# A decoder layer with a mixture of experts: new orders of the attention jobs, of the totals and of the choice count, and one spread product for eight

## The chip, the cores and the metric

The kernel runs on one core of a Trainium2 chip. The metric is the device time of one execution in microseconds: 1090.24 us, the median of three (1089.75 to 1091.65).

A core has five engines with a queue of instructions each, run in order: TensorE (PE, matrix products and transposes, writing to eight banks of PSUM), VectorE (DVE), ScalarE (ACT), GpSimd (POOL), and SyncE (SP), which here only starts transfers. Engines wait for each other by semaphores. PSUM is the accumulation memory, SBUF the working memory.

## The reference

32 rows of 128 tokens with 256 features go through one decoder layer. All arithmetic is float32.

```python
x = _layernorm(x + _L0_attn_ref(x, Wq, bq, Wk, bk, Wv, bv, Wo, bo))        # 16 heads of 16
x = _layernorm(x + _L0_xattn_ref(ctx, ctx, x, Wk, Wv, bv, Wq, bq, Wo, bo)) # one head of 256
x = _layernorm(x + _L0_ffn_ref(x, ...))

def _L0_ffn_ref(X, ...):
    h = rmsnorm(X, norm1_w)
    ...                                    # a second self-attention, 16 heads of 16
    X = X + ctx @ wo
    h2 = rmsnorm(X, norm2_w).reshape(B * S, d)
    probs = jax.nn.softmax(h2 @ router_w, axis=-1)
    topw, topi = jax.lax.top_k(probs, 2)   # 2 of 8 experts for each token
    topw = jax.nn.softmax(topw, axis=-1)
    combine = jnp.sum(jax.nn.one_hot(topi, 8) * topw[..., None], axis=1)
    shared = swiglu(h2, sh_gate, sh_up, sh_down)
    eout = ...                             # swiglu of every expert, width 512
    return X + shared + jnp.einsum('etd,te->td', eout, combine)
```

## The kernel before

Each float32 product is computed as three products of split operands: a high part, rounded (names with `hi`, made by ScalarE), and the rest (names with `lo`, made by VectorE or GpSimd).

**Phase A** (0 to 582 us in the trace) does everything up to the router's logits, for 16 pairs of batch rows. The work of a pair is cut into some ninety named jobs. `SCHEDULE` has one list of (job, lag) for each engine. `in_order` runs through iterations `it` and, in each, through the list, and emits the job for pair `it - lag` where there is one:

```python
return [(job, it - lag) for it in range(PAIRS + MAX_LAG) for job, lag in SCHEDULE[engine] if 0 <= it - lag < PAIRS]
```

So several pairs are in work at once, and each engine's queue repeats with a period of one pair. A job waits for those jobs of other engines that write what it reads. `BANK` says in which PSUM banks a job of TensorE writes. It waits there too, for the reader (`LAST_READ`) of whatever used the bank before:

```python
for other, its_pair in had_bank[job, pair]:
    after(pe, LAST_READ[other], its_pair)
```

Names that the change and the prediction speak of, with the line in the kernel before. The first self-attention: `qk1`, `v1` (L384, projections of x), `s1_0`, `s1_1` (L457, scores of two halves), `max1`, `sub1` (VectorE), `exp1` (ScalarE, L607), `den1` (VectorE, L819 and L821), `t1` (L463, transposes of p), `o1` on TensorE and its reader `o1e` (VectorE, L827, p<-psum,rden). `turn_x1`, then `x1_lo` (L772), lead to the cross-attention, whose value rows are `vo`, `voe` (L849). The second self-attention, on h: `norm_h` (ScalarE, L657, h_in), `turn_h` (TensorE, L405), `h_hi` (ScalarE, L664), `h_lo` (VectorE, L874), `q3`, `k3`, `v3` (L384), scores `s3_0`, `s3_1` (L525), row maxima `max3` (L881 and the copies L887), `tm_0`, `tm_1` (TensorE, L531, transposes of neg_max), scores again transposed `s3t` (L539), `exp3` (ScalarE, L693), `pv3_0`, `pv3_1` (L549), `pvc_0`, `pvc_1` (ScalarE, three copies each, L702 to L705), `e3_0`, `e3_1` (VectorE, L906), `r3_0`, `r3_1` (VectorE, L912 and L913), `o3e` (GpSimd), `out3` (L384), `x3` (L920). The router: `turn_h2`, `logits`, `lgc` (ScalarE), `turn_lg` (L567), `lge` (VectorE, L924).

**Phase B** (582 to 1090 us) is the MoE part. VectorE picks each token's two experts (to L1582), TensorE counts the choices with two matmuls (L1364, L1365, `count_choices`), VectorE makes places of the counts, compares them with all blocks (`hits`, L1667) and places (`lefts`, L1672), GpSimd multiplies `hits` by the token's number (`spread`, L1882), and TensorE turns the two into the table of tokens by place (`invert`). Beside this TensorE runs `UNITS` of work: first 8 pairs of rows through the shared expert, then 31 full and 9 half tiles of routed tokens, gathered and sent back by GpSimd, and then the other 8 pairs ("late"). A unit is `gate_up(n, 0)`, `gate_up(n, 1)` (L1321), each followed by `prod` on VectorE (L1754), `act_hi` on ScalarE (L1441) and `act_lo` on VectorE (L1763), and `down_unit(n)` (L1343). Two pieces of `gate_up` may be ahead of `prod`. For each unit VectorE also makes `tok_lo` (L1736).

For the last norm GpSimd starts transfers that read two sets of results from HBM and add them to `acc` (L1929), by groups of pairs in the order of `TOTALS`, all in one queue. The two sets are taken in turn, a group's second waiting for its first. VectorE waits for a pair's group before it finishes it. `FINISH` is the order of pairs in the last norm, and the two tuples `FINISHED` and `NORMALIZED` say how many of them VectorE and ScalarE have done behind each late unit.

Of the kernel before, what the change touches and what calls it, by code (L numbers as in the profile page):

```python
# [21 lines left out]
ALU = mybir.AluOpType  # L22
# [3 lines left out]
P = 128  # L26
# [3 lines left out]
PAIRS = B // 2  # L30
# [22 lines left out]
PIECE = 4  # L53
# [6 lines left out]
FINISHED = (0, 0, 0, 2, 4, 8, 12, 14)  # L60
NORMALIZED = (0, 0, 0, 0, 2, 4, 8, 12)
# [11 lines left out]
    "act": [  # L73
# [5 lines left out]
    "dve": [  # L79
# [5 lines left out]
    "pool": [  # L85
        ("norm_x2", 5), ("root1", 4), ("root_h", 5), ("norm_x1", 4), ("x_lo", 1), ("root_h2", 7), ("o3e_0", 6),
        ("o3e_1", 6), ("res_bias", 3), ("sum", 7), ("ctx_lo", 3), ("root2", 4),],
    "sp": [
        ("store_sum", 8), ("load_v1", 3), ("store_q1", 2), ("load_x", 1), ("load_ctx", 3), ("load_res", 3),
        ("store_v1", 2), ("store_h2t", 8), ("load_k1", 2), ("store_h2", 7), ("load_q1", 2),],  # L90
}
BANK = {
# [5 lines left out]
}  # L98
BUFS = {"ctx_t": 2, "x_res": 1, "x1": 1, "vo": 1, "x2": 5, "v3": 2}

# [927 lines left out]
def phase_b(nc, t, scratch, sem, kept, all_stored, out):  # L1028
# [6 lines left out]
    with ctx:  # L1035
# [201 lines left out]
        with nc.Block() as block:  # L1237
# [47 lines left out]
            def _(pe):  # L1285
# [81 lines left out]
                for n in range(UNITS):  # L1367
                    gate_up(n, 0)
                    if n == 1:
                        count_choices()  # L1370
# [707 lines left out]
```

## Time and profile before

| | |
|---|---|
| Median of three | 1090.24 us |
| Profiled execution | 1091.65 us, its span 1089.8 us |
| Mean granted clock of TensorE | 0.971 of full speed |
| Busy: PE, DVE, ACT, POOL | 1010.1, 845.9, 679.9, 519.9 us |
| PE busy 0 to 100 us | 77.02 us |
| PE busy 480 to 582 us | 75.80 us of 102 |
| PE busy 582 to 635 us | 41.65 us of 53 |
| PE busy 635 to 998 us | 363.00 us of 363 |
| PE busy 998 to 1090 us | 73.14 us of 92 |

The span is the time from the first to the last instruction. The profiled execution's own time is 1.85 us longer. The engine that is never idle sets the time of a stretch: this is TensorE in the middle of both phases, and it is idle at the beginning, around the passage from phase A to phase B, and at the end.

### The profile page before, as it was taken

The numbers are of one execution on the slowest core, as the hardware profiler recorded it, in microseconds if no ns is written. First come the engines' busy times: TensorE is split into PE (matmuls) and PEld (weight loads), VectorE is DVE, ScalarE is ACT, GpSimd is POOL, SyncE is SP. The second block draws the span as 40 slices with busy tenths as digits, with TensorE's granted clock in tenths as the row PEclk, the third lists the DMA queues.
The fourth block names the chain that finished last, engine by engine and source line by source line (L and its number), as shares of the span: only waits on it lengthen the run. The fifth ranks groups of instructions, "written<-read, shape, count | busy, mean of one in ns | idle before, by whom it ended". The sixth has DMA issues, their size and how long they took to land. (4 is left out here: it accounts for less than half of the span.)

```text
span 1089.8 us, 30349 instructions
## 1 busy us (share of the span) xinstructions
PE 1010.1 (93%) x11710; PEld 943.0 (87%) x11710; DVE 845.9 (78%) x1564; ACT 679.9 (62%) x1435; POOL 519.9 (48%) x539
## 2 busy tenths in 40 slices
PE   5789999999999999999766899999999999999984
PEld 4678888888888888887555799999999999999984
DVE  2758888988888998898745886878888888885445
ACT  2346566766766676677644335778777777775335
POOL 4244554454565445455330143566676655663132
PEclk9999999999999999999976899999999999999988
DMA  7764445545454544433012306689888777771973
GB/s 208 141 119 79 82 77 101 112 95 107 100 108 82 106 109 98 97 72 108 31 50 74 89 20 222 220 252 335 288 263 263 244 252 259 259 238 56 215 171 116
DMA packets 273710, 161.22 MB, mean 148 GB/s; under 512 B 213472, under 2 KB 238944, under 8 KB 272928
## 3 DMA queue, kind: packets, MB, share of 16 engines
q1 hardware_dynamic: 262576, 127.62, 43.6%
q0 software_dynamic: 9408, 29.18, 10.1%
q10 hardware_dynamic: 1584, 2.49, 0.7%
q8 instruction: 94, 1.54, 0.6%
q14 instruction: 48, 0.39, 0.1%
HBM read 120.54 MB, written 38.70 MB: 146 GB/s over the span
## 5 line engine op out<-in xcount | busy, mean ns | idle before, releaser
L1896 POOL DMA_INDIRECT kept_weights<-h_scratch,source_row x71 | 99.1, 1396 | 112.4 <-DVE tok_lo L1743 84.4
L1905 POOL DMA_INDIRECT results_scratch<-kept_late,result_row x71 | 95.2, 1340 | 50.5 <-ACT kept_late L1459 34.6
L1441 ACT ACTIVATE act_hi<-prod 128x512 fp32r<-128x512 f32 x94 | 59.3, 631 | 75.5 <-DVE prod L1754 75.5
L1754 DVE TENSOR_TENSOR prod<-kept_weights,up 128x512 f32<-128x512 f32 (+1 forms) x112 | 71.6, 640 | 32.6 <-ACT kept_weights L1434 16.3
L693 ACT ACTIVATE p3t<-psum 128x512 f32<-128x512 f32 x128 | 67.7, 601 | 45.7 <-PE psum L539 45.7
L1412 ACT ACTIVATE we_hi<-w_raw 128x1024 fp32r<-128x1024 f32 x81 | 85.6, 1057 | 5.4 <-PE down L1343 5.4
L963 POOL TENSOR_TENSOR x_lo<-x_t,x_hi 128x512 fp32r<-128x512 f32 x16 | 20.5, 1279 | 142.4 <-ACT x_hi L599 142.3
L881 DVE TENSOR_REDUCE max<-psum 128x16 f32<-128x2048 f32 x32 | 73.3, 2290 | 5.1 <-PE psum L525 2.5
L1763 DVE TENSOR_TENSOR act_lo<-prod,act_hi 128x512 fp32r<-128x512 f32 x94 | 65.7, 699 | 13.7 <-ACT act_hi L1441 13.4
L384 PE MATMUL psum<-kept_room,x_hi 128*128 128x512 f32 (+1 forms) x256 | 63.3, 371 | 12.7 <-POOL x_lo L963 11.9
L1434 ACT ACTIVATE kept_weights<-gate 128x512 f32<-128x512 f32 (+1 forms) x112 | 62.3, 556 | 20.4 <-PE gate L1321 20.1
L384 PEld LDWEIGHTS psum<-kept_room,x_hi 128*128 128x128 f32 x256 | 41.6, 199 | 22.7 <-issue 16.3
L1730 DVE TENSOR_TENSOR we_lo_second<-w_raw,we_hi 128x1024 fp32r<-128x1024 f32 x42 | 51.3, 1222 | 12.0 <-ACT we_hi L1412 10.9
L913 DVE RECIPROCAL rden<-rden 128x256 f32<-128x256 f32 x32 | 56.1, 1753 | 1.1
L1730 DVE TENSOR_TENSOR we_lo<-w_raw,we_hi 128x1024 fp32r<-128x1024 f32 x39 | 47.6, 1220 | 8.9 <-ACT we_hi L1412 8.8
L1321 PE MATMUL gate<-tok_hi,we_hi 128*128 128x256 f32 x248 | 51.3, 288 | 0.0
L1459 ACT ACTIVATE kept_late<-down,slot_weights 128x256 f32<-128x256 f32 x71 | 30.1, 470 | 33.1 <-PE down L1343 33.1
L1321 PE MATMUL up<-tok_hi,we_hi 128*128 128x256 f32 x248 | 50.0, 283 | 0.0
L1321 PE MATMUL up<-tok_lo,we_hi 128*128 128x256 f32 x248 | 50.0, 283 | 0.0
L1321 PE MATMUL gate<-tok_lo,we_hi 128*128 128x256 f32 x248 | 49.9, 283 | 0.0
L967 POOL TENSOR_TENSOR ctx_lo<-ctx_t,ctx_hi 128x512 fp32r<-128x512 f32 x16 | 20.7, 1294 | 57.5 <-ACT ctx_hi L603 57.4
L1343 PE MATMUL down<-we_hi,act_hi 128*128 128x256 f32 x284 | 48.0, 291 | 0.0
(335 smaller groups left out, 3476.9 us busy)
## 6 DMA issues: line engine op xcount, KB each, us to landing
w_raw<-in_w_gate SPq DMA_DIRECT2D x27, 512.0 KB, 4.0
w_raw<-in_w_up SPq DMA_DIRECT2D x27, 512.0 KB, 5.2
w_raw<-in_w_down SPq DMA_DIRECT2D x27, 512.0 KB, 6.4
raw_gate<-in_w_gate SPq DMA_DIRECT2D x13, 512.0 KB, 4.0
passed<-in_w_up SPq DMA_DIRECT2D x13, 512.0 KB, 5.4
passed<-in_w_down SPq DMA_DIRECT2D x13, 512.0 KB, 7.1
x_t<-in_x_t SPq DMA_DIRECT2D x16, 256.0 KB, 3.9
q_scratch<-qk SPq DMA_DIRECT2D x16, 256.0 KB, 2.3
```

The source lines that it names most:

```text
L384: mm = pe.matmul(dst, x(dk), y(dk), start=(n == 1), stop=(n == 3 * DK))
L693: act.activation(p3t[:, a, 4 * j:4 * j + 4, :], bank[f"s3t_{a}"][:, 512 * j:512 * (j + 1)].rearrange("p (h n) -> p h n", h=4), ACT.Exp)\
L881: half_step(dve.tensor_reduce(max3[:, a, :], bank[f"s3_{a}"].rearrange("p (h n) -> p h n", h=H), AX.X, ALU.max, negate=True))
L1321: mm = pe.matmul(bank[:, fi * UT:(fi + 1) * UT], wp[:, kind, dk * DFF + f * P:dk * DFF + (f + 1) * P], hp[:, n % 2, dk, :], start=(m == 0) ...
L1412: act.activation(w_hi[:, kind, :], raw_of(use)[kind], ACT.Copy).then_inc(w_hi_done, 1)
L1434: act.activation(used(silu[:, h, :], n), used(gate[h][:, :], n), ACT.Silu).then_inc(silu_done, 1)
L1441: act.activation(act_hi[:, n % 2, h * FH:(h + 1) * FH, :], prod[:, h, :].rearrange("p (f n) -> p f n", f=FH), ACT.Copy).then_inc(act_hi_do ...
L1730: dve.tensor_tensor(w_lo[:, kind, :], raw_of(use)[kind], w_hi[:, kind, :].bitcast(F32), ALU.subtract).then_inc(w_lo_done, 1)
L1754: dve.tensor_tensor(used(prod[:, h, :], n), used(silu[:, h, :], n), used(up[h][:, :], n), ALU.mult).then_inc(prod_done, 1)
L1763: dve.tensor_tensor(act_lo[:, n % 2, h * FH:(h + 1) * FH, :], prod[:, h, :].rearrange("p (f n) -> p f n", f=FH), act_hi[:, n % 2, h * FH:( ...
L1896: pool.indirect_dma_start(out=slot_rows[:, i % 2, j, :], out_offset=None, in_=by_token, in_offset=bass.IndirectOffsetOnAxis(ap=source_row[ ...
L1905: pool.indirect_dma_start(out=scratch["results"], out_offset=bass.IndirectOffsetOnAxis(ap=result_row[:, at:at + 1], axis=0), in_=y_rows[:, ...
```

## The change

It does five things.

1. `SCHEDULE` and `BANK` are other tables. On TensorE, in each period, v1 comes ahead of turn_h and pv3_1 (before, behind pv3_1), qk1_0 ahead of s3t_0, the logits between s1_0 and s3t_1, which parts s1_0 from s1_1, turn_lg and out3 ahead of s1_1 and pv3_0, t1_1 ahead of q3, turn_h2 ahead of to1_1, vo ahead of o1_0. On ScalarE pvc_0 comes ahead of exp1_0 and h_hi, and lgc, sq_h, norm_h, exp3, sq_h2, norm_h2 and o1hi_1 change places. On VectorE x3 and lge come ahead of max1_1; from there on the order is e3_0, v1e, h_lo, e3_1, r3_0, den1_0, x1_lo, den1_1, r3_1, voe, o1e_0, max3_0, o1e_1 (before: den1_0, h_lo, e3_0, r3_0, v1e, e3_1, x1_lo, r3_1, den1_1, o1e_0, voe, max3_0, o1e_1). On GpSimd the residual's bias and the residual sum come earlier, on SyncE the loads and stores change places. Of the banks, tm_0 goes from 4 to 6 (o1_1 uses 6 before it), turn_h from 1 to 5, turn_x1 from 5 to 2, t1_0 from 7 to 3, t1_1 from 1 to 0, q3 from 0 to 1, k3 from 2 to 6, and some others move. The largest lag goes from 8 to 7.
2. The groups of totals come in another order: pairs 13 to 15 third, not last.
3. `FINISHED` and `NORMALIZED` have 10 where they had 12.
4. `count_choices` moves ahead by one half unit, from behind `gate_up(1, 0)` to behind `gate_up(0, 1)`.
5. The spread product is one instruction of 32 picks by 71 slots for each half, not eight of 4 picks.

```diff
-PIECE = 4
...
-FINISHED = (0, 0, 0, 2, 4, 8, 12, 14)
-NORMALIZED = (0, 0, 0, 0, 2, 4, 8, 12)
+FINISHED = (0, 0, 0, 2, 4, 8, 10, 14)
+NORMALIZED = (0, 0, 0, 0, 2, 4, 8, 10)
...
-        ("s3t_1", 4), ("qk1_1", 0), ("s1_0", 1), ("s1_1", 1), ("pv3_0", 4), ("out3", 5), ("turn_lg", 6),
-        ("turn_h", 3), ("pv3_1", 4), ("v1", 0),],
...
+        ("turn_lg", 6), ("out3", 5), ("s1_1", 1), ("pv3_0", 4), ("v1", 0), ("turn_h", 3), ("pv3_1", 4), ("t1_0", 1),
...
@@ -1146,7 +1140,7 @@
             sem(n) for n in ("chosen_done", "ranked", "rank_read", "table_done"))
         ones_b_set, pool_set = sem("ones_b_set"), sem("pool_set")
 
-        TOTALS = [range(8, 10), range(10, 13), range(0, 4), range(4, BEFORE), range(13, PAIRS)]
+        TOTALS = [range(8, 10), range(10, 13), range(13, PAIRS), range(0, 4), range(4, BEFORE)]
         total_of = {pair: g for g, pairs in enumerate(TOTALS) for pair in pairs}
         total_loaded = [sem(f"total_loaded{g}") for g in range(len(TOTALS))]
         act_turned, half_lo_done = sem("act_turned"), sem("half_lo_done")
@@ -1355,19 +1349,8 @@
                             mm = pe.matmul(table, lefts[:, k, :], spread[:, k, :], start=(k == 0), stop=(k == PICKS - 1))
                     mm.then_inc(inverted, 1)
 
-                def count_choices():
-
-                    pe.wait_ge(loaded, 16 * 3)
-                    pe.wait_ge(ones_b_set, 1)
-                    pe.wait_ge(chosen_done, 1)
-                    picks = chosen[:, :, :].rearrange("p e b -> p (e b)")
-                    pe.matmul(down[1][:, 0:E * B], tri[:, :], picks, start=True, stop=True)
-                    pe.matmul(down[1][:, E * B:2 * E * B], ones[:, :], picks, start=True, stop=True).then_inc(ranked, 1)
-
                 for n in range(UNITS):
                     gate_up(n, 0)
-                    if n == 1:
-                        count_choices()
                     if n < FIRST_TILE - 1:
                         gate_up(n, 1)
                         if n == 2:
@@ -1395,6 +1378,13 @@
                             turn_products(n)
                     if n in INVERT:
                         invert(INVERT[n])
+                    if n == 0:
+                        pe.wait_ge(loaded, 16 * 3)
+                        pe.wait_ge(ones_b_set, 1)
+                        pe.wait_ge(chosen_done, 1)
+                        picks = chosen[:, :, :].rearrange("p e b -> p (e b)")
+                        pe.matmul(down[1][:, 0:E * B], tri[:, :], picks, start=True, stop=True)
+                        pe.matmul(down[1][:, E * B:2 * E * B], ones[:, :], picks, start=True, stop=True).then_inc(ranked, 1)
                 down_unit(UNITS - 1)
 
             @block.scalar
@@ -1877,11 +1867,9 @@
                 pool.wait_ge(loaded, 16 * 3)
                 for half in range(2):
                     pool.wait_ge(hits_done, half + 1)
-                    for at in range(half * B, (half + 1) * B, PIECE):
-                        picks = slice(at, at + PIECE)
-                        ins = pool.tensor_tensor(spread[:, picks, SLOTS:2 * SLOTS], hits[:, picks, :],
-                                                 c["pick"][:, picks].unsqueeze(2).to_broadcast([P, PIECE, SLOTS]), ALU.mult)
-                    ins.then_inc(hits_by_pick, 1)
+                    picks = slice(half * B, (half + 1) * B)
+                    pool.tensor_tensor(spread[:, picks, SLOTS:2 * SLOTS], hits[:, picks, :],
+                                       c["pick"][:, picks].unsqueeze(2).to_broadcast([P, B, SLOTS]), ALU.mult).then_inc(hits_by_pick, 1)
                 all_stored(pool)
                 pool.wait_ge(weights_stored, 16)
                 pool.wait_ge(inverse_done, 2)
```

Two places of phase A, in the order in which each engine's queue now stands. The first is VectorE in the repeating part, from the first reading of pv3_1 (e3_1, rden3<-psum) to the reading of o1. Before, from e3_1 on (x1_lo, r3_1, den1_1, o1e_0, voe, max3_0, o1e_1):

```order
L906 SCALAR_TENSOR_TENSOR rden3<-psum,head_mask,rden3 128x256
L772 TENSOR_TENSOR x1_lo<-psum,x1_hi 128x512
L912 STREAM_SHUFFLE rden3<-rden3 128x256
L913 RECIPROCAL rden3<-rden3 128x256
L819 TENSOR_REDUCE den1<-p1 128x32
L821 RECIPROCAL rden1<-den1 128x32
L827 TENSOR_TENSOR p1<-psum,rden1 128x512
L849 TENSOR_TENSOR vo<-psum,b_vo 128x512
L881 TENSOR_REDUCE max3<-psum 128x16
L887 COPY neg_max3<-max3 128x8x16 x2
L827 TENSOR_TENSOR p1<-psum,rden1 128x512
```

With the change (e3_1, r3_0, den1_0, x1_lo, den1_1, r3_1, voe, o1e_0; max3_0 is the next):

```order
L900 SCALAR_TENSOR_TENSOR rden3<-psum,head_mask,rden3 128x256
L906 STREAM_SHUFFLE rden3<-rden3 128x256
L907 RECIPROCAL rden3<-rden3 128x256
L813 TENSOR_REDUCE den1<-p1 128x32
L815 RECIPROCAL rden1<-den1 128x32
L766 TENSOR_TENSOR x1_lo<-psum,x1_hi 128x512
L813 TENSOR_REDUCE den1<-p1 128x32
L815 RECIPROCAL rden1<-den1 128x32
L906 STREAM_SHUFFLE rden3<-rden3 128x256
L907 RECIPROCAL rden3<-rden3 128x256
L843 TENSOR_TENSOR vo<-psum,b_vo 128x512
L821 TENSOR_TENSOR p1<-psum,rden1 128x512
```

Behind e3_1 and ahead of max3_0 there are now also a shuffle with its reciprocal (r3_0) and a sum with its reciprocal (den1_0); o1e_0 stands behind voe.

The second is TensorE from the scores of the first attention (s1, L457 before and L451 with the change) to pv3_1. Before, s1_0 and s1_1 in one, pv3_0, out3, turn_lg, turn_h, pv3_1:

```order
L457 MATMUL psum<-kbd,qc 32x128 x32
L549 MATMUL psum<-p3t,v3 32x128 x16
L384 MATMUL psum<-wo3_hi,o3_hi 128x256 x2
L384 MATMUL psum<-wo3_lo,o3_hi 128x256 x2
L384 MATMUL psum<-wo3_hi,o3_lo 128x256 x2
L384 MATMUL psum<-wo3_hi,o3_hi 128x256 x2
L384 MATMUL psum<-wo3_lo,o3_hi 128x256 x2
L384 MATMUL psum<-wo3_hi,o3_lo 128x256 x2
L567 MATMUL psum<-ident,logit_t 128x128
L405 MATMUL psum<-ident,h_in 128x128 x4
L549 MATMUL psum<-p3t,v3 32x128 x16
```

With the change (s1_1, pv3_0, v1 in four rows, turn_h, pv3_1):

```order
L451 MATMUL psum<-kbd,qc 32x128 x16
L543 MATMUL psum<-p3t,v3 32x128 x16
L378 MATMUL psum<-kept_room,x_hi 128x256 x4
L378 MATMUL psum<-kept_room,x_lo 128x256 x2
L378 MATMUL psum<-kept_room,x_hi 128x256 x4
L378 MATMUL psum<-kept_room,x_lo 128x256 x2
L399 MATMUL psum<-ident,h_in 128x128 x4
L543 MATMUL psum<-p3t,v3 32x128 x16
```

v1 (kept_room,x) now stands between pv3_0 and turn_h; out3 and turn_lg have gone ahead of s1_1.

## Rows read from the trace of the kernel before

**Rows 1.** Busy time by stretch, 100 to 480 us (us, instructions, clock, DMA)
```profile
core 0: us, PE busy (x) PEld busy (x) DVE busy (x) ACT busy (x) POOL busy (x), PEclk, DMA share, GB/s
...
100.00:480.00 380.00, 379.54 (x5821) 336.68 (x5810) 337.50 (x659) 258.03 (x653) 198.73 (x238) 1.00 0.49 99
```

**Rows 2.** Timeline of TensorE, 275 to 308 us: start, duration, engine, line, operation, tiles [idle]
```profile
275.33 0.38 PE L531 MATMUL psum<-ident,neg_max 128*128 128x128 f32 x2
...
292.08 0.60 PE L405 MATMUL psum<-ident,h_in 128*128 128x128 f32 x4
...
293.62 0.74 PE L384 MATMUL psum<-kept_room,x_hi 128*128 128x256 f32 x4
...
295.16 0.60 PE L463 MATMUL psum<-ident,p 128*128 128x128 f32 x4
...
307.19 0.38 PE L531 MATMUL psum<-ident,neg_max 128*128 128x128 f32 x2
```

**Rows 3.** Timeline of ScalarE, 292 to 297 us
```profile
292.72 0.84 ACT L664 ACTIVATE h_hi<-psum,norm 128x256 fp32r<-128x256 f32 x2 [1.61 <-PE psum L405]
...
294.52 0.66 ACT L607 ACTIVATE p<-p 128x512 f32<-128x512 f32 x1
...
295.75 0.52 ACT L705 ACTIVATE apart<-psum,head_mask 128x256 f32<-128x256 f32 x1
```

**Rows 4.** Timeline of VectorE, 292 to 308 us
```profile
292.88 0.68 DVE L819 TENSOR_REDUCE den<-p 128x32 f32<-128x512 f32 x1
...
293.86 0.78 DVE L874 SCALAR_TENSOR_TENSOR h_lo<-psum,norm,h_hi 128x256 fp32r<-128x256 f32 x2
294.69 0.48 DVE L906 SCALAR_TENSOR_TENSOR rden<-psum,head_mask,rden 128x256 f32<-128x256 f32 x1
...
297.37 0.63 DVE L802 TENSOR_TENSOR v<-psum,b_v 128x512 f32<-128x512 f32 x1
297.91 0.47 DVE L906 SCALAR_TENSOR_TENSOR rden<-psum,head_mask,rden 128x256 f32<-128x256 f32 x1
...
303.31 2.29 DVE L881 TENSOR_REDUCE max<-psum 128x16 f32<-128x2048 f32 x1
...
306.30 0.68 DVE L827 TENSOR_TENSOR p<-psum,rden 128x512 f32<-128x512 f32 x1
```

**Rows 5.** Timeline of TensorE in the ramp, 68 to 78 us
```profile
71.60 0.79 PE L405 MATMUL psum<-ident,h_in 128*128 128x128 f32 x4 [2.73 <-ACT h_in L657]
...
75.84 0.48 PE L384 MATMUL psum<-h_hi,wq_hi 128*128 128x256 f32 x2
```

**Rows 6.** Timeline of VectorE in the ramp
```profile
73.30 0.88 DVE L874 SCALAR_TENSOR_TENSOR h_lo<-psum,norm,h_hi 128x256 fp32r<-128x256 f32 x2 [0.22 <-ACT h_hi L664]
```

**Rows 7.** GpSimd's line 1882, 618 to 645 us: ns min/median/max, first and last start
```profile
engine op xcount: duration ns min/median/max, first and last start us, forms
L1882 POOL TENSOR_TENSOR spread<-hits,spread_consts x16: 654/662/2937, 621.2 to 636.6; 128x284 bf16<-128x284 bf16 x16
```

**Rows 8.** Timeline of VectorE, 618 to 632 us
```profile
618.56 2.52 DVE L1667 TENSOR_TENSOR hits<-spread_consts,slot_block 128x2272 bf16<-128x2272 f32 x1
...
624.84 2.98 DVE L1667 TENSOR_TENSOR hits<-spread_consts,slot_block 128x2272 bf16<-128x2272 f32 x1
...
628.93 1.18 DVE L1736 TENSOR_TENSOR tok_lo<-kept_tokens,tok_hi 128x512 fp32r<-128x512 f32 x1
```

**Rows 9.** Timeline of TensorE at the start of the MoE stage
```profile
593.88 0.40 PE L1321 MATMUL gate<-tok_hi,ws_hi 128*128 128x256 f32 x2
...
597.19 0.67 PE L1364 MATMUL down<-w_raw,tri 128*128 128x256 f32 x2 [0.28 <-DVE w_raw L1582]
...
612.61 0.80 PE L1321 MATMUL gate<-tok_hi,ws_hi 128*128 128x256 f32 x2 [4.09 <-DVE prod L1754]
...
634.50 0.50 PE L1321 MATMUL gate<-tok_hi,ws_hi 128*128 128x256 f32 x2 [1.19 <-DVE prod L1754]
```

**Rows 10.** Timeline of GpSimd in the tail
```profile
1044.75 0.85 POOL L1929 DMA_DIRECT2D acc<-results_scratch  x1 [8.64 <-DMA acc<-results_scratch]
...
1045.97 0.20 POOL L1944 TENSOR_SCALAR var_eps_b<-mean_var_b 128x4 f32<-128x4 f32 x1
```

**Rows 11.** Timeline of VectorE in the tail
```profile
1050.21 0.69 DVE L1754 TENSOR_TENSOR prod<-kept_weights,up 128x512 f32<-128x512 f32 x1 [7.92 <-ACT kept_weights L1434]
```

More of the change, by code:

```diff
@@ L59 @@
 FINISH = (8, 9, 0, 1, 2, 3, 10, 11, 4, 5, 6, 7, 12, 13, 14, 15)
-FINISHED = (0, 0, 0, 2, 4, 8, 12, 14)
-NORMALIZED = (0, 0, 0, 0, 2, 4, 8, 12)
+FINISHED = (0, 0, 0, 2, 4, 8, 10, 14)
+NORMALIZED = (0, 0, 0, 0, 2, 4, 8, 10)
 SCHEDULE = {
[6 rows of a table removed]
-    "act": [
[5 rows of a table removed]
-    "dve": [
[5 rows of a table removed]
[L85 to L90, printed above, removed]
[8 rows of a table added]
+        ("x_hi", 0), ("qxe", 3), ("o1hi_0", 2), ("expx", 3), ("h2e", 6), ("pxe", 3), ("o1hi_1", 2),
[10 rows of a table added]
 }
 BANK = {
[5 rows of a table removed]
[5 rows of a table added]
 }
```

41 rows, old and new, of tables (BANK, SCHEDULE) are left out of this document.

## The prediction, as it went on record before the changed kernel was run

> **What bounds the kernel now.** I read the busy table by stretch first, then the waits, then the order of single instructions. From 100 to 480 us TensorE is busy 379.54 of 380 us at a granted clock of 1.00 [rows 1]: no other engine holds it up in the repeating part of the attention. One pair of batch rows costs the distance between two starts of the same job, tm_0 at 275.33 and at 307.19, 31.86 us [rows 2]. From 634.50, where TensorE waits for the last time in the early part of the MoE stage, the weights stage is again TensorE's own. So there are four places at which this change can act: the repeating attention loop, where it can only add a wait or remove TensorE's own work; the ramp; the start of the MoE stage up to 634.5; and the tail behind the last tile.
>
> **The repeating loop.** The same jobs run per pair, so busy time stays; what matters is whether the new order closes a loop of dependencies longer than 31.86 us. It does, by my walk. tm_0 now writes bank 6, which o1_1 used before it, so TensorE cannot start tm_0 before VectorE has read o1_1 (job o1e_1), and o1e_1 is now the last job of VectorE's list. I follow one turn of this loop with the durations of the rows:
> - TensorE, tm_0 to the end of turn_h: before 275.33 to 292.08 + 0.60 = 292.68, 17.35 us. The list between is the same set of jobs but for v1, which now stands ahead of turn_h: 293.62 to 295.16, 1.54 [rows 2]. Together 18.89.
> - ScalarE behind turn_h: h_hi 0.84, then exp1_1 and pvc_1, 294.52 to 295.75 + 0.52, 1.75 [rows 3]: 2.59. pvc_0 now stands ahead of h_hi and is not in the path.
> - VectorE behind pvc_1: e3_1 needs it, and behind e3_1 now stand r3_0, den1_0, x1_lo, den1_1, r3_1, voe and o1e_0. Before, den1_0, r3_0 and e3_0 stood ahead of e3_1. The whole stretch from den1_0 (292.88) to max3_0 (303.31) is 10.43 without a gap; off it come the three jobs that stay ahead of e3_1: h_lo 294.69 - 293.86 = 0.83, e3_0 0.48 (the row at 294.69), v1e 297.91 - 297.37 = 0.54 [rows 4]. 8.58 is left. Before, only 303.31 - 297.91 = 5.40 lay behind e3_1.
> - VectorE max3_0, the two copies and o1e_1: 303.31 to 306.30 + 0.68 = 306.98, 3.67 [rows 4]. Then TensorE may start tm_0.
>
> The sum is 18.89 + 2.59 + 8.58 + 3.67 = 33.73. Rows that follow on one engine overlap by about 0.1 where I added whole durations, and handing over costs about as little, so I take 33.4, that is 1.5 us a pair more than 31.86. The ends: 1.9 (the plain sum), and 0.7 if half of the excess is my adding of pieces. A pair whose loop is complete pays it: pairs 0 to 11 do, 12 times; behind them qk1 and v1 of further pairs are missing, and the loop has room. 12 x 1.54 = **+18.5** (8.4 to 22.8). It shows as a wait of TensorE at tm_0; nothing hides it, since every job behind tm_0 moves with it.
>
> **Ramp and drain.** In the ramp turn_h of the first pair waits 2.73 us for h_in at 71.60 [rows 5]. v1, which needs nothing new, now stands ahead and fills that wait. What is late next is q3: it starts at 75.84 and needs h_lo, ready at 73.30 + 0.88 = 74.18 [rows 5, 6]. So 1.66 of the 2.73 comes back, and a little as t1_1 moves ahead: **-1.9** (0 to -2.7). In the drain TensorE already waits; pvc_0 ahead of h_hi delays the second attention of the last pairs by some 0.3 each, r3_0 behind e3_1 and the residual sum ahead of o3e the last pair by 0.9, and the logits of one pair come 0.4 earlier: **+1.0** (0 to 2), an estimate from the durations of such jobs in rows 3 and 4.
>
> **One spread product in place of eight.** GpSimd multiplied in 16 pieces of 128x284, most of them 662 ns, one 2937 ns [rows 7]. The long one is a piece that began while VectorE was in a `hits` operation and ended with it. The reverse shows too: `hits` takes 2.52 alone and 2.98 beside pieces, tok_lo 1.18 [rows 8]. Each is stretched by less than one piece: the two engines shut each other out for one instruction. The rule of the Trainium skill, "SBUF — State Buffer", section "SBUF: two separate sides", is that the shared port pair goes as an exclusive lock to one VectorE operation with two SBUF inputs or one GpSimd operation, for its whole length; by that rule, merging the pieces makes the longest wait of VectorE one whole merged product. The trace agrees, with the 0.46 us of stretch.
>
> A product of 2272 columns is not in the trace. From above: 8 x 0.662 = 5.3 us; from below: with the fixed part of a small instruction taken off each piece (0.20 us at four columns [rows 10]: 8 x 0.46 + 0.2), 3.9. The page "GPSIMD Engine Reference" of the Trainium skill, section "Elementwise — side-by-side cycle accounting", has 4497 ns for 2048 elements; by it the product is estimated at 5.0 us, and the term below at about +4.5. VectorE's act_lo, then tok_lo fall behind it, and the product that TensorE awaits at 634.50 [rows 9] comes later by a merged product less the stretch of the pieces that goes: 2.1 (short product, and one stretched `hits` less) to 4.9. I take the middle, **+3.5**; if no such lock holds, 0. Behind 634.50 nothing waits, so it stays to the end.
>
> **Counting the choices earlier.** The two matmuls start at 597.19, when VectorE's choice is ready, and TensorE has been through one half unit since 593.88 [rows 9]. Placed ahead of it, they leave TensorE idle for 3.3 us and the half unit behind them ends 3.1 later. The cover is the 4.09 us that TensorE waits at 612.61 for VectorE, whose own work there (the ranking) starts from the same moment as before. **0**; if the clock is low behind the stall and eats the last 1 us of cover, +1.
>
> **Tail.** The queue that adds the results is in order; at 1044.75 GpSimd gets free from a wait of 8.64 for it [rows 10]. With pairs 13 to 15 read back third and not last, the totals of pairs 0 to 7 each come one place later. GpSimd is freed perhaps a pair's share earlier, 8.64 / 8 = 1.1, but the moments of pairs 0 to 3 now wait behind that group, and VectorE gets to its product of 1050.21 [rows 11] no earlier: 0, between -1 and two such shares late. FINISHED and NORMALIZED move one pair of final norms from one late unit to the next: +0.4, since the last one carries more. **+0.4** (-1 to +2).
>
> **The sum.** 18.5 - 1.9 + 1.0 + 3.5 + 0 + 0.4 = +21.5 on the profiled execution's 1091.65 (span 1089.8 and 1.9 around it). It was the slowest of the three; on the median of 1090.24 the same sum gives **1111.7 us**.
>
> **Rivals.**
> 1. *The loop doesn't bind (faster).* If VectorE and ScalarE need at most 31.86 - 18.89 = 12.97 us from the end of turn_h to o1e_1, and not my 14.84, TensorE stays full, and only the ramp's -1.9 and up to -1 in the tail are left, with the spread product hidden behind ScalarE: 1090.2 - 2.9 = 1087.3. For it: a single order of jobs leaves slack that the walk can't see, and VectorE is busy only 337.50 of the 380 us of the loop [rows 1]. Against: the durations are of this very loop, and 1.9 us is much to be wrong by.
> 2. *The loop binds by almost nothing.* Then +2 to +8 of spread product, drain and tail are left: 1092 to 1098.
> 3. *No lock.* The merged product costs nothing; the rest stands: 1111.7 - 3.5 = 1108.2.
> 4. *The clock falls at each new wait.* A wait of some 1.5 us before tm_0 in each pair could drop the granted clock to its lower level, 1.2 GHz, for a while. Behind the 2.73 us wait, v1 took 74.75 - 72.04 = 2.71 us [rows 5] rather than 1.54: +1.2 for that job and 0.2 for turn_h. At 1.2 + 0.4 for what follows, 12 x 1.6 = +19: about 1131. Against: the wait of 1.19 us ahead of 634.50 left the matmul at 0.50; that of 4.09 made it 0.80 [rows 9]. 1.5 is nearer to the first.
>
> **How the numbers follow.** Forecast 0.61; rival 1 0.09; rival 2 0.12; rival 3 0.10; rival 4 0.05; 0.03 for mishaps elsewhere. The time is that of the forecast. Its bounds: low, 1090.2 + 8.4 - 2.7 + 0 + 0 - 1 = 1094.9, and 1098 where not all low ends meet; high, with the ramp at its -1.9, 1090.2 + 22.8 - 1.9 + 2 + 4.9 + 1 + 2 = 1121. The range 1096 to 1120 leaves out rival 1, half of rival 2, rival 4 and a little of the forecast. 0.2% (2.2 us) is about what a measurement of this kernel can tell from no change. Faster by more is rival 1: 0.09; within it, its upper edge and the low edge of rival 2: 0.04; slower: 0.87.
>
> **What would show it.** In the changed kernel's profile: a period of tm_0 of 33.2 to 33.7 us, TensorE waiting 1 to 2 us before each tm_0 for VectorE's o1e_1 or the copies of max3_0; no wait of turn_h in the ramp; two spread products of 4 to 5 us with VectorE's tok_lo or act_lo stretched beside them, and the product TensorE awaits near 634.5 later by that; 3 us of waiting before the counting matmuls and about 1 left of the 4.09. The forecast is wrong if the period is 31.9 or less, or if the waits stand at another job.

## The result: 1.6% slower, and the profile after

The changed kernel takes 1107.71 us (median of three, 1106.47 to 1108.61) against 1090.24: a ratio of 1.0156, 95% interval 1.0134 to 1.0179, or 17.5 us more. The forecast was 1111.7 us, in a range of 1096 to 1120. The direction, the place and the mechanism of the largest term came as forecast. Two terms were too large, one too small, and behind two of the terms stands a cause that I had not put there, the granted clock. The ratios below leave out one execution of the tail's run, which took 2473 us where the eleven others took 1088 to 1093.

The waits of TensorE from 100 to 480 us, in the profile of the changed kernel (columns: what waits, for whom; us in total, times, longest):

```profile
PE psum L525 <- DVE p L821: 14.3, 12, 1.5
PE psum L457 <- ACT p L601: 0.6, 2, 0.5
```

L525 is tm_0 and L821 is o1e_1: twelve times TensorE stops before tm_0 until VectorE has read o1_1 out of bank 6. The kernel before had no such wait. The row of the stretch that answers to [rows 1]:

```profile
core 0: us, PE busy (x) PEld busy (x) DVE busy (x) ACT busy (x) POOL busy (x), PEclk, DMA share, GB/s
...
100.00:480.00 380.00, 365.00 (x5548) 323.40 (x5547) 318.07 (x632) 245.36 (x630) 187.37 (x227) 1.00 0.47 95
```

TensorE is busy 365.00 us of 380 where it was 379.54, at the same full clock of 1.00. Less work fits into the same stretch on every engine: this is a loop of waiting, not slower work.

One turn of the loop. First TensorE (start, duration, engine, line, operation, tiles, and in brackets the idle time before it with its releaser), to be held against [rows 2]:

```profile
412.27 0.44 PE L525 MATMUL psum<-ident,neg_max 128*128 128x128 f32 x2 [1.17 <-DVE p L821]
...
430.42 0.60 PE L399 MATMUL psum<-ident,h_in 128*128 128x128 f32 x4
...
445.18 0.44 PE L525 MATMUL psum<-ident,neg_max 128*128 128x128 f32 x2 [1.16 <-DVE p L821]
```

ScalarE behind turn_h, against [rows 3]: h_hi, and the last of the three copies of pvc_1.

```profile
431.06 0.84 ACT L658 ACTIVATE h_hi<-psum,norm 128x256 fp32r<-128x256 f32 x2
...
433.02 0.49 ACT L699 ACTIVATE apart<-psum,head_mask 128x256 f32<-128x256 f32 x1
```

VectorE behind pvc_1, against [rows 4]: e3_1, max3_0, its copies, and o1e_1.

```profile
433.54 0.48 DVE L900 SCALAR_TENSOR_TENSOR rden<-psum,head_mask,rden 128x256 f32<-128x256 f32 x1 [0.73 <-ACT apart L699]
...
441.85 2.28 DVE L875 TENSOR_REDUCE max<-psum 128x16 f32<-128x2048 f32 x1
444.16 0.36 DVE L881 COPY neg_max<-max 128x128 f32<-128x128 f32 x2
444.44 0.68 DVE L821 TENSOR_TENSOR p<-psum,rden 128x512 f32<-128x512 f32 x1
```

The reader sees the whole circle: tm_0 at 412.27, turn_h ends at 431.02, pvc_1 at 433.51, e3_1 starts 0.03 later after VectorE has waited 0.73 for it, o1e_1 ends at 445.12, and tm_0 starts 0.06 later. The turn takes 32.91 us, against 31.86 before. The copies of neg_max (444.16) take 0.36 us. In the trace before they took 0.74, beside a product of GpSimd (the second view), and 0.36 (at 311.07) where no such product stood beside them:

```profile
305.64 0.74 DVE L887 COPY neg_max<-max 128x128 f32<-128x128 f32 x2
```

```profile
305.43 0.73 POOL L996 TENSOR_TENSOR o<-o,apart 128x256 f32<-128x256 f32 x1
```

The start of the MoE stage. VectorE, with the line of the two merged products of GpSimd below it (ns min/median/max, first and last start):

```profile
636.50 1.87 DVE L1753 TENSOR_TENSOR act_lo<-prod,act_hi 128x512 fp32r<-128x512 f32 x1 [2.22 <-ACT act_hi L1431]
638.29 2.51 DVE L1657 TENSOR_TENSOR hits<-spread_consts,slot_block 128x2272 bf16<-128x2272 f32 x1
640.73 0.67 DVE L1744 TENSOR_TENSOR prod<-kept_weights,up 128x512 f32<-128x512 f32 x1
641.33 0.68 DVE L1761 COPY acc<-down 128x512 f32<-128x512 f32 x1
641.93 3.49 DVE L1726 TENSOR_TENSOR tok_lo<-kept_tokens,tok_hi 128x512 fp32r<-128x512 f32 x1
```

```profile
L1871 POOL TENSOR_TENSOR spread<-hits,spread_consts x2: 3981/3982/3982, 633.8 to 640.9; 128x2272 bf16<-128x2272 bf16 x2
```

Before, `hits` and tok_lo were held by 0.5 us each [rows 8]. Now tok_lo lasts 3.49 us in place of 0.68, to 645.42. On TensorE (against [rows 9]):

```profile
609.74 0.67 PE L1386 MATMUL down<-w_raw,tri 128*128 128x256 f32 x2 [2.69 <-DVE w_raw L1572]
...
625.22 0.51 PE L1315 MATMUL gate<-tok_hi,ws_hi 128*128 128x256 f32 x2 [1.38 <-DVE prod L1744]
...
645.47 0.80 PE L1315 MATMUL gate<-tok_hi,ws_hi 128*128 128x256 f32 x2 [3.89 <-DVE tok_lo L1726]
```

The counting matmuls wait 2.69 us instead of 0.28, and the wait behind them is 1.38 instead of 4.09: one pays for the other. The wait of 3.89 for tok_lo is new (before, 0.53 at 630.17). It costs more than itself. The windows show the half unit of TensorE that this wait ends, before and with the change (the last columns are the granted clock, the DMA share and GB/s):

```profile
630.17:633.31 3.14, 3.14 (x24) 2.94 (x24) 3.14 (x2) 1.51 (x1) 3.14 (x3) 1.00 0.24 84
```

```profile
645.47:649.84 4.37, 4.37 (x24) 4.37 (x25) 3.67 (x4) 0.99 (x2) 0.00 (x0) 0.63 0.23 60
```

Behind the longer wait the granted clock is 0.63 and the same matmuls take 4.37 us, not 3.14.

The tail. TensorE's third group of matmuls from the end, and ScalarE's last normalization, before:

```profile
1076.24 0.64 PE L1343 MATMUL down<-ws_hi,act_hi 128*128 128x256 f32 x4
```

```profile
1082.43 2.07 ACT L1468 ACTIVATE acc<-acc,shift,rstd_b 128x256 f32<-128x256 f32 x4 [1.90 <-POOL shift L1948]
```

and with the change:

```profile
1090.95 0.64 PE L1337 MATMUL down<-ws_hi,act_hi 128*128 128x256 f32 x4
```

```profile
1098.22 2.07 ACT L1458 ACTIVATE acc<-acc,shift,rstd_b 128x256 f32<-128x256 f32 x4 [1.02 <-POOL shift L1936]
```

From the matmul to the normalization it was 6.19 us, and is 7.27.

**The difference by stretches.** Each mark but the two ends of the span is the start of an instruction in the trace: tm_0 of the first, second, 13th and last pair, the first matmul of the MoE stage, the first of a routed tile, and the matmul just shown.

| Stretch | before | changed | difference |
|---|---|---|---|
| start to first tm_0 | 87.06 | 84.67 | -2.4 |
| first to second tm_0 | 29.63 | 32.03 | +2.4 |
| second to 13th (11 turns) | 349.91 | 361.40 | +11.5 |
| 13th to last | 80.01 | 82.10 | +2.1 |
| last tm_0 to first MoE matmul | 39.32 | 38.31 | -1.0 |
| first MoE matmul to first routed tile | 87.82 | 90.49 | +2.7 |
| routed tile to last down matmul | 402.49 | 401.95 | -0.5 |
| from there to the end of the span | 13.56 | 14.65 | +1.1 |

The differences add up to 15.8 us, the difference of the two spans; the medians differ by 17.5. The first and the fifth stretch differ from run to run by some 2 us in kernels whose code there is the same, and their differences are read below over several runs. The others repeat within 0.1 us in most runs, but not in all.

### The profile page after: what moved, and what is told of

Its sections match the earlier page's. It is cut to its first block and busy times, and to the rows that moved or that the text cites. A ratio compares the mean times of both kernels' runs of the same rounds, so it can differ in the third digit from the quotient of the medians.

```text
span 1105.6 us, 30332 instructions
## 1 busy us (share of the span) xinstructions
PE 1006.2 (91%) x11710; PEld 939.2 (85%) x11710; DVE 838.6 (76%) x1564; ACT 675.1 (61%) x1435; POOL 506.3 (46%) x525
## 3 DMA queue, kind: packets, MB, share of 16 engines
q10 hardware_dynamic: 1584, 2.49, 0.7%
## 5 line engine op out<-in xcount | busy, mean ns | idle before, releaser
L1744 DVE TENSOR_TENSOR prod<-kept_weights,up 128x512 f32<-128x512 f32 (+1 forms) x112 | 71.6, 640 | 26.1 <-PE up L1315 14.4
L968 POOL TENSOR_TENSOR x_res<-x_res,b_o 128x512 f32<-128x512 f32 x16 | 21.0, 1313 | 62.2 <-DMA x_res<-in_x 62.2
```

The costliest lines, as they stand in the source:

```text
L1744: dve.tensor_tensor(used(prod[:, h, :], n), used(silu[:, h, :], n), used(up[h][:, :], n), ALU.mult).then_inc(prod_done, 1)
```

## The experiments

The first four take the change apart, each adding one part to the kernel before. Each time is the median of 2 executions (the runs with tm_0 in another bank and with v1 moved back), 3 (r3_0), 4 (the orders) or 6 to 12 (the others).

### The new orders and banks alone

```diff
-        ("s3t_1", 4), ("qk1_1", 0), ("s1_0", 1), ("s1_1", 1), ("pv3_0", 4), ("out3", 5), ("turn_lg", 6),
-        ("turn_h", 3), ("pv3_1", 4), ("v1", 0),],
...
+        ("turn_lg", 6), ("out3", 5), ("s1_1", 1), ("pv3_0", 4), ("v1", 0), ("turn_h", 3), ("pv3_1", 4), ("t1_0", 1),
...
```

> The kernel before with the new SCHEDULE and BANK alone. Theory: all of the loss up to the start of the MoE stage is the loop through tm_0, bank 6 and o1e_1. In the two traces that start stands at 585.93 and 598.51, so +12.6 us: about 1102.8 us, with twelve waits of 1.2 to 1.5 us before tm_0 and a period of 32.9 us. Rival: parts of the change act on each other, and the tables alone cost under 10 or over 15.

Measured: 1103.53 us against 1089.94, ratio 1.0124 (1.0098 to 1.0151), +13.6. Its waits from 100 to 480 us:

```profile
PE psum L526 <- DVE p L822: 14.3, 12, 1.5
```

All of SCHEDULE and BANK is exchanged. The same twelve waits and the same total. From the second to the last tm_0 it takes 443.60 us (443.50 in the changed kernel, 429.92 before), and behind the first MoE matmul everything is as before (87.81 and 402.40). Four fifths of the loss are in the tables.

### One spread product alone

```diff
-                    for at in range(half * B, (half + 1) * B, PIECE):
-                        picks = slice(at, at + PIECE)
...
+                    picks = slice(half * B, (half + 1) * B)
...
```

> The kernel before with one spread product for eight alone. Theory (the two engines shut each other out for one instruction): VectorE's act_lo and tok_lo are stretched as in the changed kernel (1.87 and 3.49 us), the product awaited at 634.50 comes late, +2.7 us: about 1092.9. Rival 1 (the stretch is hidden, and the 2.7 us between the two traces come from the count's new place): 0, 1090.2. Rival 2: merging saves GpSimd work and is faster by up to 1.

Measured: 1092.65 us, ratio 1.0028 (1.0015 to 1.0042), +2.7. From the first MoE matmul to the first routed tile: 90.52 us. So this part carries the whole 2.7 of that stretch. VectorE's act_lo takes 1.87 and tok_lo 3.49 here as well; both rivals fall. TensorE waits 3.90 us for tok_lo, and the half unit behind that wait takes 4.46 us at a granted clock of 0.62.

### The tail's three tables alone

```diff
-FINISHED = (0, 0, 0, 2, 4, 8, 12, 14)
+FINISHED = (0, 0, 0, 2, 4, 8, 10, 14)
...
-        TOTALS = [range(8, 10), range(10, 13), range(0, 4), range(4, BEFORE), range(13, PAIRS)]
+        TOTALS = [range(8, 10), range(10, 13), range(13, PAIRS), range(0, 4), range(4, BEFORE)]
```

(NORMALIZED likewise.)

> The kernel before with the new TOTALS, FINISHED and NORMALIZED alone. Theory: the last matmul comes 0.5 us earlier in the changed kernel relative to the weights stage and the end 1.1 later behind it, so +0.6: about 1090.8. Rival: the tail's length is set by the queue of adding transfers whatever their order, 0; or the new order frees GpSimd sooner and it is faster by 1.

Measured: 1091.18 us against 1089.94, ratio 1.0002 (0.9989 to 1.0015). The timing cannot tell +0.6 from nothing. The stretches can: 402.01 to the last down matmul (402.49 before) and 14.63 behind it (13.56), as in the changed kernel. +0.6 holds as what the two traces show; its effect on the time was not resolved.

### The count's new place alone

```diff
                 for n in range(UNITS):
                     gate_up(n, 0)
-                    if n == 1:
-                        count_choices()
...
+                    if n == 0:
...
+                        pe.wait_ge(chosen_done, 1)
...
```

> The kernel before with the two counting matmuls ahead of gate_up(1, 0) alone. Theory: TensorE waits some 3 us for the choice, and the later wait of 4.09 us shrinks by as much, 0: 1090.2. Rival 1: it costs the 2.7 us that the start of the MoE stage lost: 1092.9. Rival 2: the ranking starts a little earlier, -0.5.

Measured: 1089.71 us, ratio 1.0001 (0.9986 to 1.0016); 87.88 us in the stretch of 87.82. TensorE's waits in this run:

```profile
593.01 1.19 PE L1392 MATMUL down<-w_raw,tri 128*128 128x256 f32 x2 [4.00 <-DVE w_raw L1578]
...
608.51 0.50 PE L1321 MATMUL gate<-tok_hi,ws_hi 128*128 128x256 f32 x2 [0.51 <-DVE prod L1750]
```

The wait for the choice is 4.00 us, and of the later one 0.51 is left. Behind the 4.00 the granted clock was 0.58 for 6 us (593.01 to 599.21), and the cover paid for that too. It is nearly used up: by these rows, another half microsecond of delay would show.

### tm_0 in another bank

```diff
-"tm_0": (6,)
+"tm_0": (5,)
```

> The changed kernel with tm_0 in bank 5 (behind qx) in place of bank 6 (behind o1_1), all orders kept. Theory (the loop runs through VectorE's list, and the bank only fixes its last 0.6 us): tm_0 no longer waits for o1e_1 (ends 445.12) but for the copies of max3_0 (end 444.52), so the period falls from 32.92 to 32.3, tm_0 still waits 0.6 us, now for neg_max, -7 us: about 1100.5. Rival (the shared bank is the cause): the period falls to 31.8 and no wait is left, -13: 1094.5.

Measured (the changed kernel otherwise): 1100.37 us, period 32.33. The waits of TensorE from 120 to 460 us:

```profile
PE psum L525 <- DVE neg_max L881: 6.5, 10, 0.7
```

A wait of 0.65 us a turn is left of 1.17, and it has another releaser, as the theory said. The shared bank costs the last 0.5 us of the loop, not the loop.

### r3_0 ahead of e3_1

```diff
-("h_lo", 4), ("e3_1", 5), ("r3_0", 5), ("den1_0", 2)
+("h_lo", 4), ("r3_0", 5), ("e3_1", 5), ("den1_0", 2)
```

> The changed kernel with r3_0 (shuffle and reciprocal, 2.1 us) ahead of e3_1 on VectorE, bank 6 kept. Theory: r3_0 partly fills the 0.73 us in which VectorE waits for pvc_1; max3_0 starts 0.78 earlier, period 32.1 to 32.2, the wait at tm_0 0.4 us, -9 us: about 1098.5. Rival (the loop is TensorE's bank alone, or ScalarE's): VectorE's order changes nothing, 1107.7.

Measured (the changed kernel otherwise): 1096.40 us, period 31.99. The waits from 120 to 460 us:

```profile
PE psum L525 <- DVE p L821: 3.0, 10, 0.3
```

One job moved on VectorE brings 0.86 us a pair and 11 us in all, somewhat more than the 9 expected. The loop does go through what stands behind e3_1.

### v1 behind pv3_1 again

```diff
-("pv3_0", 4), ("v1", 0), ("turn_h", 3), ("pv3_1", 4)
+("pv3_0", 4), ("turn_h", 3), ("pv3_1", 4), ("v1", 0)
...
-("v1e", 1), ("h_lo", 4), ("e3_1", 5)
+("h_lo", 4), ("v1e", 1), ("e3_1", 5)
```

> The changed kernel with v1 behind pv3_1 on TensorE as before, and VectorE's h_lo ahead of v1e; bank 6 kept. Theory: turn_h comes 1.54 us earlier in the loop, pvc_1 ends near 432.0; v1e now holds VectorE until 432.7, so 0.9 of it comes back: period 31.8 to 32.0, wait at most 0.3, -11 to -13.5: about 1095.5. Rival (v1's place doesn't matter, TensorE only swaps the order of its own work): 1107.7.

Measured: 1109.70 us, period 32.87. The expectation was wrong by the whole of its gain: -11 to -13.5 us were forecast, and it is no faster than the changed kernel. From 120 to 460 us TensorE waits at two places:

```profile
PE psum L399 <- DVE p L807: 6.7, 10, 0.7
PE psum L525 <- DVE p L821: 4.5, 10, 0.5
```

and on VectorE, ahead of e3_1:

```profile
434.78 0.69 DVE L796 TENSOR_TENSOR v<-psum,b_v 128x512 f32<-128x512 f32 x1 [0.38 <-PE psum L378]
435.39 0.47 DVE L900 SCALAR_TENSOR_TENSOR rden<-psum,head_mask,rden 128x256 f32<-128x256 f32 x1
```

Two things took the gain. turn_h is now in bank 5 behind s1_1, and with v1 gone from between them it waits 0.67 us for sub1_1 (L807). And v1, now computed later, holds v1e, which stands ahead of e3_1: e3_1 starts 21.30 us behind tm_0 (435.39 - 414.09), where it was 21.27 (433.54 - 412.27). v1's place is therefore one of several that end at the same time; this run does not show what it costs by itself.

### Pieces of 16 picks

```diff
-PIECE = 4
+PIECE = 16
```

> The kernel before with the spread product in pieces of 16 picks (2 for each half, about 2.0 us each). Theory (an engine waits for the other's current instruction, not for a share): tok_lo at 626.27 in the run with one merged product was held to the end of a 3.98 us product, and is now held for the first piece, 3.49 becomes 1.6 to 1.8 us, act_lo stays at 1.9; from the first MoE matmul to the first routed tile it takes 88.0 to 88.7 us (87.8 with pieces of 4, 90.5 merged). Rival (GpSimd's traffic slows VectorE in proportion): half of the loss or more stays, 89.2 or above.

Measured (the kernel before otherwise): 1091.77 us, ratio 1.0013 (0.9999 to 1.0026), which the timing alone can't tell from no change; 91.15 us in the stretch of 87.82. No better than one product. VectorE:

```profile
626.79 0.67 DVE L1754 TENSOR_TENSOR prod<-kept_weights,up 128x512 f32<-128x512 f32 x1
627.39 0.68 DVE L1771 COPY acc<-down 128x512 f32<-128x512 f32 x1
627.99 1.59 DVE L1736 TENSOR_TENSOR tok_lo<-kept_tokens,tok_hi 128x512 fp32r<-128x512 f32 x1
629.50 2.57 DVE L1763 TENSOR_TENSOR act_lo<-prod,act_hi 128x512 fp32r<-128x512 f32 x1
```

tok_lo came as expected (1.6 to 1.8), but I had left out the second piece: it catches act_lo, which takes 2.57. The two together are 4.16 us, and 3.49 + 0.68 = 4.17 with one merged product. The rival's number came nearer, but its mechanism, a share of the traffic, does not fit these rows: prod and the copy ahead of tok_lo run beside a piece (it began at 626.95) at their usual 0.67 and 0.68. The clock is a part of the rest. TensorE now waits twice, 1.99 us for tok_lo and 2.15 for the next prod, and these are its windows behind the two waits:

```profile
629.63:632.77 3.14, 3.14 (x24) 2.94 (x24) 3.14 (x2) 1.10 (x1) 1.89 (x1) 1.00 0.31 84
634.92:639.38 4.46, 4.46 (x24) 4.46 (x25) 3.81 (x4) 1.91 (x4) 0.00 (x0) 0.62 0.00 0
```

The half unit behind the second wait took 2.97 us before (634.50 to 637.47) and takes 4.46 now, so 1.5 of the 3.3 us are the lower clock. Without them 89.7 would be left, an estimate, which is still above the theory's 88.0 to 88.7.

### Pieces of 2 picks

```diff
-PIECE = 4
+PIECE = 2
```

> The kernel before with the spread product in pieces of 2 picks (16 for each half). Theory (VectorE's next operation with two SBUF inputs waits for one piece, and then GpSimd waits for all of it): tok_lo, act_lo and hits are stretched by at most 0.35 us, from the first MoE matmul to the first routed tile 87.3 to 87.8 us. Rival (what counts is GpSimd's total time, with more fixed parts now): 88.2 or more.

Measured (the kernel before otherwise): 1088.94 us, ratio 0.9987 (0.9974 to 1.0001), so the timing alone doesn't settle it, but 86.72 us in the stretch of 87.82, better than expected. GpSimd's line and VectorE:

```profile
L1882 POOL TENSOR_TENSOR spread<-hits,spread_consts x32: 416/423/2699, 619.8 to 643.2; 128x142 bf16<-128x142 bf16 x32
```

```profile
623.33 2.74 DVE L1667 TENSOR_TENSOR hits<-spread_consts,slot_block 128x2272 bf16<-128x2272 f32 x1
...
627.20 0.86 DVE L1736 TENSOR_TENSOR tok_lo<-kept_tokens,tok_hi 128x512 fp32r<-128x512 f32 x1
627.98 0.91 DVE L1763 TENSOR_TENSOR act_lo<-prod,act_hi 128x512 fp32r<-128x512 f32 x1
```

Each operation is held by 0.2 to 0.3 us. The product ends later (the last piece starts at 643.2, before at 636.6), and nobody waits for it.

### Both cures of the loop together

```diff
-"tm_0": (6,)
+"tm_0": (5,)
...
-("h_lo", 4), ("e3_1", 5), ("r3_0", 5), ("den1_0", 2)
+("h_lo", 4), ("r3_0", 5), ("e3_1", 5), ("den1_0", 2)
```

> The kernel before with the new SCHEDULE and BANK, but tm_0 in bank 5 and r3_0 ahead of e3_1; spread product, count and tail as before. Theory: the bank took 0.52 and the place of r3_0 0.86 off a period of 32.85; together 1.38 is more than the 1.05 by which it exceeds 31.81, so TensorE fills again, no wait at tm_0, period 31.75 to 31.81. The ramp keeps its -1.9 up to the first tm_0, the next one and the drain give about 1.5 back: 1089 to 1090, no difference from before that can be measured. Rival (a third job of the new order closes another loop at once): period 32.0 to 32.4, 1092 to 1096.

Measured: 1086.69 us against 1089.79, ratio 0.9973 (0.9963 to 0.9982): faster than before, where no difference was expected. From 120 to 460 us TensorE has no wait left, and tm_0 starts at

```profile
271.36 0.38 PE L526 MATMUL psum<-ident,neg_max 128*128 128x128 f32 x2
...
302.89 0.38 PE L526 MATMUL psum<-ident,neg_max 128*128 128x128 f32 x2
```

so a pair takes 31.5 us with TensorE full (31.49 in the mean of eleven), not 31.75 to 31.81. From the first to the 13th tm_0 it is 377.01 us against 379.54 before, -2.5; the drain takes 1.2 of that back, and the first tm_0 comes some 2 us earlier.

### The best of both

```diff
-"tm_0": (6,)
+"tm_0": (5,)
...
-("h_lo", 4), ("e3_1", 5), ("r3_0", 5), ("den1_0", 2)
+("h_lo", 4), ("r3_0", 5), ("e3_1", 5), ("den1_0", 2)
...
-PIECE = 4
+PIECE = 2
```

> The orders of the run with tm_0 in bank 5 and r3_0 ahead of e3_1 (period 31.49, ratio to before 0.9973) together with the spread product in pieces of 2 picks (1.1 us less from the first MoE matmul to the first routed tile). Theory: the two act in different stages, so the gains add: 1089.8 - 2.9 - 1.1 = 1085.8. Rival: the gain of small pieces is lost in the later weights stage, which has to start its loads anyway: 1086.9.

Measured: 1086.01 us against 1089.64, ratio 0.9962 (0.9945 to 0.9978). The stretches hold both gains: period 31.49 and 86.72 us. This version beats the kernel before by 3.6 us and the changed one by more than 21. What the small pieces add shows in the stretch; the ratios with and without them (0.9962 and 0.9973) have intervals that overlap.

## Why the prediction came out as it did, step by step

- **What bounds.** Held in the loop: TensorE's waits carry the difference. At the start of the MoE stage the waits are joined by work at a lower clock. Two of the signs that I had named did not come: the period is 32.9 us and not 33.2 to 33.7, and turn_h still waits in the ramp.
- **The repeating loop, +18.5: right mechanism, mis-sized.** From the first to the 13th tm_0 it is 393.43 us against 379.54, +13.9. The walk's parts, forecast and then measured in the turn from 412.27: TensorE 18.89 and 18.75; ScalarE 2.59 and 2.49; VectorE behind pvc_1 8.58 and 8.31; max3_0 to the end of o1e_1 3.67 and 3.27; the handings over, for which I had set nothing, 0.09. The sum is 33.73 and 32.91. The largest miss is the last VectorE part, 0.40: the two copies of neg_max took 0.74 beside a product of GpSimd and take 0.36 without one. The walk had fixed durations for instructions that stand in other company in the new order. I had taken off 0.3 for overlaps; 0.8 was right. Twelve turns by that 0.5 are 5.9 us too much; the first turn cost 2.4 and not 1.05, which gives 1.3 back. "Busy time stays" was not quite right either: with no wait a pair of the new orders takes 31.49 us and not 31.81, so the loop wastes 1.36 us a turn, of which the new orders give 0.32 back.
- **The loop, that it is one.** The experiments on the bank and on r3_0 took 0.52 and 0.86 us off the period, each at the piece of the circle that the walk names.
- **Ramp, -1.9: the number held, its reason only in part.** The first tm_0 starts at 84.97 to 87.06 in the six runs that have the old orders (mean 86.1) and at 83.44 to 84.67 in the six with v1 ahead of turn_h (mean 83.9): -2.2. The wait for h_in of 2.73 us [rows 5] is 0.9 to 1.1 in these six, and in the run with v1 behind pv3_1 it is 2.73 again and tm_0 starts at 86.35, so v1 does fill it. But my 1.66 came from the clock. In four of the six old traces q3 starts 2.7 us behind turn_h, hardly after h_lo (ready at 2.4), and nothing is left to gain there. In the other two, the one I read among them, it starts 4.24 and 4.26 behind, because TensorE's granted clock is 0.61 behind the wait. From turn_h to tm_0 it is 13.9 us in the four, 15.5 in the two and 13.2 in the six with the change, -1.3 in the mean. The other 0.9 is turn_h itself, which starts earlier (70.7 us in the mean, before 71.6); I had not forecast that, and its cause stays open. In the changed kernel the loop then takes the gain back in its first turn.
- **Drain, +1.0: too small.** The 13th to the last tm_0 takes 2.1 more. One of its waits is the loop's own, once more: at 508.08 tm_0 waits 1.47 us for o1e_1. I had let the loop end after 12.
- **Spread product, +3.5: mis-sized, +2.7, and the path was another.** I had let the product awaited at 634.50 come later and be waited for there. What is waited for is tok_lo, one half unit ahead of it. Counted from the first MoE matmul, the half unit behind tok_lo starts 2.7 us later than before (46.96 against 44.24); it takes 1.2 longer at the lower clock; and the wait of 1.19 at 634.50 [rows 9] is gone. With 0.1 less in the next half unit these give the 2.7, so that they come out at the size of the held tok_lo is chance. I took the middle of 2.1 and 4.9, and my working doesn't show how the 2.1 follows from a product of 3.9 us and a stretch of 0.46. The product came at 3.98 us, next to the lower of my two bounds (3.9), that is, a piece's fixed part is paid once and not eight times. By the Trainium skill, "GPSIMD Engine Reference", section "Elementwise — side-by-side cycle accounting", whose figure is for float32 elements, I had an estimate of 5.0 us; the product here is of bf16 elements, and the measured 3.98 decides.
- **Count, 0: right,** with the cover I had named: 4.09 becomes 1.38 in the changed kernel, 0.51 in the run of this part alone. In the latter the clock did fall behind the stall (0.58), and the cover was just enough.
- **Tail, +0.4: about right, +0.6,** though by other parts than mine: TensorE ends 0.5 earlier, and 1.1 more follow behind it.
- **Sum.** -2.2 + 13.9 + 2.1 + 0 (last tm_0 to MoE, 38.3 against 37.2 to 39.3 in the runs with the old orders) + 2.7 + 0 + 0.6 = +17.1, measured 17.5. That the forecast's total was only 4.0 too large owes something to chance, since the drain was too small by 1.1 where the loop and the product were too large by 5.4.
- **The rivals.** Rival 1 said that the loop does not bind if 12.97 us are enough from the end of turn_h to o1e_1. They were 445.12 - 431.02 = 14.10. Rival 3, no lock: refuted by 3.49 us of tok_lo. Rival 4, the clock falls at each wait: it stayed at 1.00 from 100 to 480 us through twelve waits of 1.2 to 1.5 us. Where a new wait was 3.89 us long, at the start of the MoE stage, it did fall, to 0.63.

## What to carry to other kernels

Where an engine is full in a repeating stretch, do not ask of a new order how much work it moves, but walk the one circle that its new last reader closes, and compare its length with the period. A walk from rows of the old trace finds the circle and who waits, but gives its length only within a few tenths of a microsecond a turn; multiplied by the turns, this is the error. Look at the granted clock behind each wait, too: what was read from one trace can be a stretch at the lower clock that the next execution doesn't have, as v1 in the ramp. Two engines that shut each other out are best fed small pieces, and the size only matters beside what the other engine runs at that time.

## What the runs showed of the hardware that I had not expected

- VectorE's operations with an input in PSUM were not held by GpSimd: prod took 0.67 and the copy 0.68 beside a piece of 2.08 us, and the next one with two inputs in SBUF was held to its end. The section "SBUF: two separate sides" of "SBUF — State Buffer" in the Trainium skill names, of VectorE's operations, those in a 2-port perf mode and those with two SBUF inputs; for the latter the trace agrees. The copies of neg_max have one input, in SBUF, and took 0.74 beside a product of GpSimd and 0.36 without; which perf mode they ran in, no trace here shows.
- The held time is not proportional to the piece: pieces of 2, 4, 16 and 32 picks (0.42, 0.66, 2.08 and 3.98 us) gave 86.72, 87.82, 91.15 and 90.52 us in the same stretch. Two pieces of 2.08 catch two operations in a row. Pieces of 16 and of 32 are not told apart: the value for 16 comes from one profile, and five profiles with one product of 32 gave 90.49, 90.50, 90.52, 91.29 and 91.42.
- A wait can cost more than its length, and not each time the same. Behind the wait of 3.9 us for tok_lo the same half unit took 4.37, 4.41 and 4.46 us at a granted clock of 0.62 to 0.63, and 5.21 and 5.28 at 0.50 to 0.51, where it takes 3.14 at 1.00; this is most of the spread of those five values. In the ramp the wait of 2.7 us left the clock at 1.00 in four traces and at 0.61 in three (over the 4.4 us behind it).
- The order of TensorE's jobs, or their banks, changes how long they take: 31.81 us a pair in the old tables and 31.49 in the new, both without a wait of TensorE. I had expected at most 0.1 less. Most of the difference stands at one place: from pvx (L507) to the next matmul it is 0.96 us where the logits follow (279.34 to 280.30), and 0.68 where qk1_0 does (275.36 to 276.04 in the run with both cures). The weight load of the logits stands idle for 0.33 us there, with nothing named that it waits for. Order and bank were not tested apart.
